# Another order inside each 128-token tile of a fused feed-forward, attention, feed-forward kernel

### Which function is being tuned?

```python
def ffn(x, W_r, W_k, W_v, mu_r, mu_k):          # x: layer-normalised
    x_prev = shift_by_one_token(x)
    xr = mu_r * x + (1.0 - mu_r) * x_prev
    xk = mu_k * x + (1.0 - mu_k) * x_prev
    r = sigmoid(xr @ W_r)
    return r * (square(relu(xk @ W_k)) @ W_v)

def attn(x, gamma, W_qkv, W_gates, b_gates, W_out):
    xn = rms_norm(x, gamma)
    q, k, v = split_heads(xn @ W_qkv)            # 16 heads of 64
    scores = q @ k_ctx.T / 8                     # a block of 32 queries sees its own and the previous 32 keys
    p = softmax(where(mask, scores, -1e9))
    out = (p @ v_ctx) * sigmoid(xn @ W_gates + b_gates)
    return merge_heads(out) @ W_out

x = x + 0.5 * ffn(layernorm(x))
x = x + attn(layernorm(x))
x = x + 0.5 * ffn(layernorm(x))
```

### What was edited?

The order of TensorE within a tile becomes: masks and scores, factor, folded queries, output, shift, all feed-forward units of the tile, value matmuls; the next tile's masks follow directly. The gates' matmuls move from the third tile of one slot to the first tile of the next slot (for the same tokens), with their eviction and exponential; the order of `WORK`, and with it which of the two banks each use takes, follows. ScalarE now does the value conversion, then the evictions of the folded queries, then the second normalisation, then the exponentials and the copies of the units. VectorE multiplies by the factor before it takes the maxima, and some of its unit work moves to the start of the following tile. On GpSimd the first difference and the first square change places.

```diff
-WORK = [(0, "F"), (0, "out"), (0, "v1"), (0, "k2"),
+WORK = [(0, "F"), (0, "out"), (0, "G"), (0, "k2"), (0, "v1"),
         (1, "F"), (1, "out"), (1, "r2"), (1, "v2"),
-        (2, "F"), (2, "out"), (2, "zT"), (2, "G"), (2, "T1"),
+        (2, "F"), (2, "out"), (2, "zT"), (2, "T1"),
         (3, "F"), (3, "out"), (3, "T2"), (3, "k1"), (3, "r1")]
 WORK_BANK = {use: 6 + i % 2 for i, use in enumerate(WORK)}
...
                 def gates(q):
-                    pe.wait_ge(s_zT, g + 3)
+                    pe.wait_ge(s_zT, g + 2)
                     take(WORK_BANK[q, "G"])
                     for i in range(TILES):
-                        tokens = zT[cur][:, WINDOW + 128 * i:WINDOW + 128 * i + 128]
+                        tokens = zT[nxt][:, WINDOW + 128 * i:WINDOW + 128 * i + 128]
                         op = mm(work(q, "G")[:, 16 * i:16 * i + 16], tokens, wg[:, :], start=True, stop=True)
                     op.then_inc(s_gp, 1)
-                    holder[WORK_BANK[q, "G"]] = (s_g, g + 3)
-
-                def units(q, late):
-                    if q == 0 and not late and group(s + 2):
+                    holder[WORK_BANK[q, "G"]] = (s_g, g + 2)
+
+                def units(q):
+                    if q == 0 and group(s + 1):
+                        gates(0)
+                    if q == 0 and group(s - 2):
+                        ffn_k(0, "k2", 1, g - 2)
+                    if q == 0 and group(s + 2):
                         ffn_v(0, "v1", 0, g + 2)
-                    if q == 0 and late and group(s - 2):
-                        ffn_k(0, "k2", 1, g - 2)
-                    if q == 1 and not late and group(s - 2):
+                    if q == 1 and group(s - 2):
                         ffn_r(1, "r2", 1, g - 2)
-                    if q == 1 and late and group(s - 2):
                         ffn_v(1, "v2", 1, g - 2)
-                    if q == 2 and not late and group(s + 2):
+                    if q == 2 and group(s + 2):
                         turn(2, "zT", z, s_zTp, g + 3, s_z, s_zT)
-                    if q == 2 and late and group(s + 2):
-                        gates(2)
-                    if q == 2 and late and group(s + 3):
+                    if q == 2 and group(s + 3):
                         turn(2, "T1", y[0], s_yTp[0], g + 4, s_y[0], s_yT[0])
-                    if q == 3 and not late and group(s - 1):
+                    if q == 3 and group(s - 1):
                         turn(3, "T2", y[1], s_yTp[1], g, s_y[1], s_yT[1])
-                    if q == 3 and not late and group(s + 3):
+                    if q == 3 and group(s + 3):
                         ffn_k(3, "k1", 0, g + 3)
-                    if q == 3 and late and group(s + 3):
                         ffn_r(3, "r1", 0, g + 3)
...
+                    folded_queries(q)
                     if projected(s, q):
...
-                    folded_queries(q)
-                    units(q, False)
+                    units(q)
                     if group(s):
                         products(q)
-                    units(q, True)
...
                     quad = QUADS * g + q
                     if q == 2 and group(s + 2):
                         normalise(2, z, g + 2, s_z)
+                    if group(s):
+                        act.wait_ge(s_pn, quad + 1)
+                        act.activation(P_hi[:, :, :], P[q % 2][:, :, :], ACT.Copy).then_inc(s_phi, 1)
+                    ahead, heads = heads_of(s, q)
+                    for j, h in enumerate(heads):
+                        act.wait_ge(s_t, HEADS * (g + ahead) + h + 1)
+                        act.activation(t[(s + ahead) % 2][:, h, :], prod(j), ACT.Copy).then_inc(s_tev, 1)
                     if q == 2 and group(s + 3):
                         normalise(0, y[0], g + 3, s_y[0])
                     if q == 3 and group(s - 1):
                         normalise(1, y[1], g - 1, s_y[1])
-                    if group(s):
-                        act.wait_ge(s_pn, quad + 1)
-                        act.activation(P_hi[:, :, :], P[q % 2][:, :, :], ACT.Copy).then_inc(s_phi, 1)
                     if scored(s, q):
                         for i in range(2):
                             act.wait_ge(s_shift, 2 * quad + 3 + i)
                             act.activation(P[(q + 1) % 2][:, i, :], S[:, i, :], ACT.Exp).then_inc(s_exp, 1)
-                    ahead, heads = heads_of(s, q)
-                    for j, h in enumerate(heads):
-                        act.wait_ge(s_t, HEADS * (g + ahead) + h + 1)
-                        act.activation(t[(s + ahead) % 2][:, h, :], prod(j), ACT.Copy).then_inc(s_tev, 1)
+                    if q == 0 and group(s + 1):
+                        act.wait_ge(s_g, g + 2)
+                        act.activation(gate[nxt][:, :, :], gate[nxt][:, :, :], ACT.Exp, scale=-1.0).then_inc(s_gexp, 1)
+                    if q == 0 and group(s - 2):
+                        relu(0, "k2", 1, g - 2)
+                    if q == 1 and group(s - 2):
+                        tanh(1, "r2", 1, g - 2, s == 2)
                     if q == 2 and group(s + 2):
                         act.wait_ge(s_zTp, g + 3)
                         act.activation(zT[cur][:, WINDOW:], work(2, "zT"), ACT.Copy).then_inc(s_zT, 1)
-                    if q == 1 and group(s - 2):
-                        tanh(1, "r2", 1, g - 2, s == 2)
+                    if q == 2 and group(s + 3):
+                        turned(2, "T1", 0, g + 3)
                     if q == 3 and group(s - 1):
                         turned(3, "T2", 1, g - 1)
                     if q == 3 and group(s + 3):
...
-                    if q == 0 and group(s - 2):
-                        relu(0, "k2", 1, g - 2)
-                    if q == 2 and group(s + 3):
-                        turned(2, "T1", 0, g + 3)
                     if q == 2 and group(s + 2):
                         if s > -2:
                             act.wait_ge(s_zk, 48 * (g + 2))
                         act.activation(z_parts[:, :, 0, :], z[:, :, :], ACT.Copy).then_inc(s_zhi, 1)
-                        act.wait_ge(s_g, g + 3)
-                        act.activation(gate[cur][:, :, :], gate[cur][:, :, :], ACT.Exp, scale=-1.0).then_inc(s_gexp, 1)
...
+                    if q == 0 and group(s - 2):
+                        mix(1, g - 2)
+                    if q == 1 and group(s + 2):
+                        gated(0, "v1", 0, g + 2)
                     if q == 2 and group(s - 2):
                         gated(1, "v2", 1, g - 2)
-                    if scored(s, q):
-                        together(maxima(q))
+                    if q == 3 and group(s + 2):
+                        dve.wait_ge(s_zT, g + 3)
+                        together(link(dve.tensor_copy(zT_hi[:, :], zT[cur][:, WINDOW:])))
+                        dve.tensor_tensor(zT_lo[:, :], zT[cur][:, WINDOW:], zT_hi[:, :].bitcast(f32), ALU.subtract
+                                          ).then_inc(s_zsplit, 1)
                     if group(s):
                         dve.wait_ge(s_factor, quad + 1)
                         dve.tensor_tensor(P[q % 2][:, :, :], P[q % 2][:, :, :],
                                           work(q, "F").unsqueeze(1).to_broadcast([128, 2, HQ]), ALU.mult
                                           ).then_inc(s_pn, 1)
-                    if q == 0 and group(s - 2):
-                        mix(1, g - 2)
-                    if q == 3 and group(s + 3):
-                        mix(0, g + 3)
-                    if q == 0 and s > FIRST:
-                        first_moments()
+                    if scored(s, q):
+                        together(maxima(q))
                     if group(s):
                         dve.wait_ge(s_phi, quad + 1)
                         dve.tensor_tensor(P_lo[:, :, :], P[q % 2][:, :, :], P_hi[:, :, :], ALU.subtract
                                           ).then_inc(s_plo, 1)
+                    if q == 0 and s > FIRST:
+                        first_moments()
+                    if q == 3 and group(s + 3):
+                        mix(0, g + 3)
                     if q == 3 and group(s + 2):
                         dve.wait_ge(s_zhi, g + 3)
                         dve.tensor_tensor(z_parts[:, :, 1, :], z[:, :, :], z_parts[:, :, 0, :], ALU.subtract
@@ -729,23 +734,17 @@
                         dve.wait_ge(s_out, quad)
                         dve.tensor_tensor(x[:, bass.ds(tile, 1), :], x[:, bass.ds(tile, 1), :],
                                           work(q, "out")[:, 0:128].unsqueeze(1), ALU.add).then_inc(s_outadd, 1)
+                    if q == 0 and group(s + 1):
+                        dve.wait_ge(s_gp, g + 2)
+                        dve.tensor_tensor(gate[nxt][:, :, :],
+                                          work(0, "G")[:, 0:64].rearrange("p (a h) -> p a h", h=HEADS),
+                                          gate_bias[:, :].unsqueeze(1).to_broadcast([128, TILES, HEADS]),
```

(16 more changed lines are left out.)

### What does the profiler show before the change?

One profiled execution on the slowest core, in us unless ns is written; L12 is line 12 of the kernel. 1 busy time (PEld: TensorE's weight loads), 2 busy tenths in 40 slices (PEclk: granted clock), 3 DMA queues, 4 the chain that ended last, 5 costly groups with the idle time before them and its releaser, 6 DMA issues.

```text
span 925.6 us, 19122 instructions
## 1 busy us (share of the span) xinstructions
PE 850.6 (92%) x6683; PEld 598.8 (65%) x6683; DVE 724.3 (78%) x2116; ACT 559.1 (60%) x1105; POOL 116.5 (13%) x132
## 2 busy tenths in 40 slices
PE   3577999999999999999999999999999999999964
PEld 2554676667765776677666666766677667766553
DVE  3337888888887888788888888878888888887962
ACT  2564656667575666757585666757666675655442
POOL 0110000111111111111211111111101111101012
PEclk9789999999999999999999999999999999999997
DMA  9100000000000000000000000000000000000000
GB/s 263 32 23 22 2 23 2 23 2 13 23 12 26 12 24 12 25 2 12 23 12 25 12 24 1 13 24 13 23 13 24 13 23 1 13 23 12 2 12 23
DMA packets 18755, 20.45 MB, mean 22 GB/s; under 512 B 1888, under 2 KB 13024, under 8 KB 18528
## 3 DMA queue, kind: packets, MB, share of 16 engines
q1 hardware_dynamic: 17936, 19.10, 6.6%
q10 hardware_dynamic: 720, 0.02, 0.0%
HBM read 6.79 MB, written 4.19 MB: 12 GB/s over the span
## 4 chain that ended last, share of the span: by engine, by line
PE 55%; DVE 25%; ACT 9%; issue 9%; DMA 1%; DVEq 0%; POOL 0%; SPq 0%; ACTq 0%; POOLq 0%
PE ps L408 13%; PE ps L357 10%; PE ps L384 5%; DVE P L710 4%; DVE m_half L647 4%; PE ps L297 4%; ACT t L508 3%; PE ps L367 3%; PE ps L290 3%; PE ps L369 3%; PE ps L368 3%; ACT P_hi L500 3%; DVE d_half L666 2%; PE ps L390 2%; PE ps L314 2%
## 5 line engine op out<-in xcount | busy, mean ns | idle before, releaser
L408 PEld LDWEIGHTS ps<-fold_vo,U 128*128 128x128 f32 x2048 | 239.1, 193 | 9.5 <-issue 4.9
L408 PE MATMUL ps<-fold_vo,U 128*128 128x128 f32 x2048 | 241.5, 277 | 3.7 <-ACT U L521 2.2
L500 ACT ACTIVATE P_hi<-P 128x1024 f16<-128x1024 f32 x64 | 67.7, 1057 | 200.1 <-DVE P L710 200.1
L521 ACT ACTIVATE U<-ps 128x512 f32<-128x512 f32 x256 | 132.2, 603 | 73.2 <-PE ps L390 73.2
L508 ACT ACTIVATE t<-ps 128x512 f32<-128x512 f32 x256 | 145.0, 602 | 9.6 <-PE ps L369 1.4
L647 DVE TRANSPOSE_TENSOR_REDUCE m_half<-ps 128x16 f32<-128x512 f32 x128 | 89.6, 710 | 71.9 <-PE ps L357 65.3
L357 PE MATMUL ps<-t,zT 128*32 128x512 f32 x1024 | 124.8, 606 | 0.0
L721 DVE TENSOR_TENSOR P_lo<-P,P_hi 128x1024 f16<-128x1024 f32 x64 | 78.0, 1219 | 39.7 <-ACT P_hi L500 39.7
L367 PE MATMUL ps<-zT_hi,fold_qk_lo 128*128 128x512 f32 x256 | 101.4, 396 | 0.0
L369 PE MATMUL ps<-zT_hi,fold_qk_hi 128*128 128x512 f32 x256 | 100.7, 393 | 0.0
L368 PE MATMUL ps<-zT_lo,fold_qk_hi 128*128 128x512 f32 x256 | 100.0, 391 | 0.0
(11 more groups left out here) (95 smaller groups left out, 1205.6 us busy)
## 6 DMA issues: line engine op xcount, KB each, us to landing
z_own<-z_parts SPq DMA_DIRECT2D x16, 256.0 KB, 2.4
out_dram<-x SPq DMA_DIRECT2D x16, 256.0 KB, 2.3
z_prev<-z_parts SPq DMA_DIRECT2D x16, 192.0 KB, 2.5
t<-in_L_attn_W_qkv_dram SPq DMA_DIRECT2D x1, 1536.0 KB, 8.3
z_prev<-z_parts SPq DMA_DIRECT2D x16, 48.0 KB, 2.1
x<-in_L_attn_x_dram SPq DMA_DIRECT2D x2, 256.0 KB, 6.0
t<-in_L_attn_W_out_dram SPq DMA_DIRECT2D x1, 512.0 KB, 10.1
cst<-in_constants_dram SPq DMA_DIRECT2D x1, 280.0 KB, 5.0
```

Of the source, the lines that this page charges most:

```text
L408: op = mm(work(q, "out")[:, 0:128], U[:, h, :, :].rearrange("p b q -> p (b q)"), fold_vo[:, h, :], start=(h == 0), stop=(h == HEADS - 1))
L500: act.activation(P_hi[:, :, :], P[q % 2][:, :, :], ACT.Copy).then_inc(s_phi, 1)
L521: act.activation(U[:, :, b, :], prod(b).rearrange("p (h q) -> p h q", q=WINDOW), ACT.Copy).then_inc(s_uev, 1)
```

### What were the times without the change?

| what | before |
| --- | --- |
| median of 3 runs (lowest to highest) | 928.14 us (927.3 to 928.68) |
| the profiled execution's time, and its span | 927.41 us, 925.6 us |
| TensorE matmul busy | 850.6 us (92%) |
| VectorE busy | 724.3 us (78%) |
| ScalarE busy | 559.1 us (60%) |
| GpSimd busy | 116.5 us (13%) |
| TensorE busy between 500 and 600 us | 99.21 us |
| mean granted TensorE clock | 0.979 |

### What was predicted before the run?

TensorE was taken as the bound. Waits of 3.0 us against gains of 1.6 us add 1.4 us per group, times 15 steady groups 21 us, less some at the ends: about 945 us, between 911 and 962 us in 8 of 10.

### Did it help?

The edit cost 2.3% of the run time.

The change makes the kernel slower: 949.19 us (median of 4 runs, 947.76 to 950.74) against 927.95 us, a ratio of 1.0229 (95% interval 1.0207 to 1.0251). The profiled execution spans 946.2 us against 925.6 us, 20.6 us more.

The account below looks back on a forecast made before the run.

Parts of the forecast that it names:

- Gain from fewer changes between 32-row and 128-row matmuls: TensorE, units ahead of the value matmuls: one crossing fewer per tile, 0.3 us gained each, 1.2 us per group.
- The 0.39 us in which value matmuls had waited for ScalarE's evictions: Third tile: this wait of the value matmuls goes, because the folded queries now come first.
- Late exponentials in the third tile: Exponentials stand behind the second normalisation (1.63 us); the masks need the score banks free: about 1.0 us of stall.
- Split of the transposed tokens into a high and a low part: Split moves behind the factor rows, folded queries start 0.4 us after the factor: about 0.7 us of stall.
- Receptance matmuls: Fourth tile: they take the preceding transposition's bank, whose 0.59 us copy stands behind two exponentials: about 1.0 us of stall.
- A further 0.3 us elsewhere: The shorter way from shift to factor adds some 0.3 us elsewhere in the group.
- Net per plain group: Per group of four tiles: 3.0 us of added waits against 1.6 us gained, 1.4 us more, in 15 steady groups.

### Why the forecast of a slower kernel held, and which of its terms did not

The kernel became slower, 949.19 us against 927.95 us, and 945 us had been forecast. The direction held. The sum behind it did not: it put all of the loss, 21 us, into waits inside the groups of 512 tokens, and those make up less than half.

**The main cause is the jump at the end of the loop body.** With the loop written out in both kernels the new order takes 925.2 us of span against 918.7 us, 6.5 us more; with the loop it is 946.2 us against 925.6 us, 20.6 us more. So about 14 of 20.6 us exist only with the loop, and 10.3 us of them stand at its four jumps and right behind. At every jump the trace has a 16 KB packet on a DMA queue of kind "instruction", a fetch, which starts 0.1 to 0.9 us behind the start of the last value matmuls; the masks of the next tile start 1.5 to 1.8 us behind its end. The old order kept eight matmuls of a feed-forward unit behind the value matmuls, some 1.1 us of work that ran meanwhile, and TensorE stood 1.38 to 1.94 us at each jump. The new order ends a slot with the value matmuls, and it stands 2.64 to 3.23 us: 5.4 us more over the four. Behind two of the jumps the clock was down too: the sixteen scores took 3.64 and 3.39 us instead of 1.92 us, at a granted clock of 0.56 and 0.66 over 6 and 5 us, which with what followed cost about 4.4 us. The forecast did not look at the loop at all.

**Gain from fewer changes between 32-row and 128-row matmuls, 0.3 us per tile: right in size where it was measured.** With the units of the first two tiles put ahead of the value matmuls in the old order, loop written out, the first tile fell from 12.76 to 12.45 us. There the gain was lost again in the next two tiles, whose outputs then waited for a bank; in the new order the outputs do not wait. The 0.39 us in which value matmuls had waited for ScalarE's evictions are gone, as forecast.

**Late exponentials in the third tile, 1.0 us of stall at the masks: the stall is of that order, but elsewhere, and only half of its cause was seen.** The masks do not wait. The next factor does, 0.65 us for VectorE's rows, and a transposition waits 0.2 us for the second normalisation. ScalarE's second normalisation does stand in front of the exponentials: moved to GpSimd, it saved 0.67 us per group. The other half is GpSimd: its difference for the next feed-forward layer falls beside VectorE's sums, where a 128x16 update takes 1.03 us instead of 0.17 us. Held back until that way is clear, it saved 0.87 us per group; both together saved 1.53 us. The Trainium skill's page "SBUF — State Buffer" (section "Who interferes with whom") says that a VectorE instruction with two SBUF inputs contends with a GpSimd instruction that reads SBUF, and that the port pair they share is an exclusive lock. The trace agrees: the update ends at 551.30 us, 0.03 us after the difference, and takes 0.17 us once the difference is elsewhere.

**Split of the transposed tokens into a high and a low part, behind the factor rows, 0.7 us of stall: right in size.** The trace shows a wait of 0.64 us, and with the split given to GpSimd the fourth tile fell by 0.85 us. But GpSimd then slowed VectorE's sums, and the group became only 0.1 us shorter.

**Receptance matmuls (`xr @ W_r` of the feed-forward layer) waiting for the bank of the transposition ahead of them, 1.0 us of stall: mis-sized; the wait cost 0.2 to 0.3 us.** The forecast left out the key matmuls (`xk @ W_k`) that stand between the two: they hold TensorE for some 0.9 us, so most of the wait runs beside work. With the receptance put back behind the value matmuls, the tile fell by 0.08 us only, since a change of rows came back with it; with ScalarE's copy moved ahead of the exponentials, by 0.3 us, because that copy still had to wait for the transposition itself.

**A further 0.3 us elsewhere:** the factor of the third tile waits 0.26 us for VectorE's rows. That this comes from the shorter way from shift to factor, as the forecast had it, was not tested.

**Net per plain group: 1.4 us forecast, 0.8 us measured** (53.0 against 52.15 us; 0.65 us with the loops written out). The forecast counted 15 such groups; the traces have 11. That makes 9 us and not 21 us. The jumps, which were not in the sum, added the 10.3 us, and the ends some 1.5 us. So the forecast time was near by luck: a term that was too large stood in for one that was missing.

**What stays open.** The fetch was not changed by itself in any run, so that the jump waits for it rests on the timing at 20 jumps. The Trainium skill's page "Advanced Engine Details and Errata" (section "ISA Cache") gives 16 KB as the size of a line of an engine's instruction store; the packets of the trace have that size. Transfers of data beside the jump are not the cause: started one tile later, they left the gap at 3.09 to 3.55 us. Nor is the wait ahead of it. With the eight matmuls back behind the value matmuls the gap fell to 1.94 to 2.50 us and not to the old 1.38 to 1.94 us; the fetches took 1.5 to 2.0 us there and 0.9 to 1.4 us in the old order, and why they did was not settled. Nor was why the clock falls behind some jumps only: in that run it fell behind three of four, once after a gap of 1.95 us, while at another jump a gap of 1.94 us left it up.

### What carries over to other kernels?

Before work is moved off the end of a loop body, look at what the engine does at the jump: work that stands last there may be hiding the jump, and a written-out loop shows in one run what the jump is worth. A stop that no wait explains is worth a look at the DMA queue of kind "instruction". When an order change brings an elementwise pass of GpSimd beside a chain of small VectorE operations, look for operations of 0.17 us that suddenly take 1 us, and hold the pass back until the chain is through. A bank's wait is only worth what is left of it after the work that stands between its release and its next use.

### What did the runs show of the hardware that was not expected?

- A jump back in a hardware loop let TensorE stand 1.4 to 3.6 us with no wait that the timeline names; written out, the same program lost 6.9 us (before) and 21.0 us (after) of span. At all 20 jumps a 16 KB instruction packet of 0.9 to 2.2 us ran, and the next matmuls started 1.5 to 1.8 us behind its end.
- Behind such stops the granted clock fell in some cases only: 2 of 4 jumps after gaps of 2.64 to 3.23 us, 3 of 4 after gaps of 1.94 to 2.50 us, 3 of 4 after gaps of 3.09 to 3.55 us, none of 4 after gaps of 1.38 to 1.94 us.
- Some VectorE operations on 128x16 tiles took 0.86 to 1.04 us instead of 0.17 us beside GpSimd's passes over 512 columns.
